# Two of three copies of turned attention probabilities moved from the vector to the scalar engine

## What was changed

The copies of the second and third burst of turned probabilities from PSUM to SBUF are made by the scalar engine, where those of the first burst are made already. They stand at the same places (2 and 5). At place 5 they come, on the scalar engine, after the exponentials of the third score burst (at place 2 it has none); at both places they come ahead of its work for the stages E, C and D. Their event is renamed from `vT` to `rT`, with the same counts.

```diff
--- before.py
+++ after.py
@@ -361,7 +361,7 @@
             E=events("E", xin=1, aG=NE, at=NM, vu=NM, vv=NM, gs=NM, gg=NM, pw2=NM, vmod=1, ays=1, vx=1),
             F=events("F", vz=1, ah=2, vhl=1, aV=4, vV=4, chain=N_CHAIN["F"]),
             B=events("B", xin=1, aq=NP, vk=NP, vnm=4 * NP, aex=8 * NP, vr=3 * NP, gP=4 * NP,
-                     aT=NP, vT=3 * NP, ao=NP),
+                     aT=NP, rT=3 * NP, ao=NP),
             C=events("C", True, vmod=1, ays=2, vx=2, vz=1, ah=1, vlc=1, vlg=1, aex=1, vgt=1, agh=1,
                      vgl=1, vxg=NE, py1=NE, store=16, chain=N_CHAIN["C"]))
 
@@ -381,7 +381,7 @@
             for pair, s in turn_bursts(it_place):
                 for a in range(2):
                     banks.use(f"turn{pair}_{s}_{a}", PT0 + a, "B",
-                              ("B", "aT", pair) if s == 0 else ("B", "vT", 3 * pair + 2 * s - 2),
+                              ("B", "aT", pair) if s == 0 else ("B", "rT", 3 * pair + 2 * s - 2),
                               BESIDE if a == 0 else None)
             for pair, s in score_bursts(it_place):
                 for a in range(2):
@@ -745,6 +745,13 @@
                 src = psum[:, PT0:PT0 + 2, :].rearrange("p h (k c) -> p h k c", c=P)
                 done("B", "aT", act.activation(turned(NT - 1), src, ACT.Copy))
 
+            def b_turned_rest(it, j, s):
+                full(act, it, f"turn{j}_{s}_1")
+                for i in BURSTS[s]:
+                    at, n = tile_column(i), (TILES[i] + 1) * P
+                    src = psum[:, PT0:PT0 + 2, at:at + n].rearrange("p h (k c) -> p h k c", c=P)
+                    done("B", "rT", act.activation(turned(TILES[i]), src, ACT.Copy))
+
             def b_attn(it, j):
                 done("B", "ao", act.activation(attn[j], full(act, it, f"o{j}")
                                                .rearrange("p (t n) -> p t n", t=NT), ACT.Identity,
@@ -796,6 +803,8 @@
                         for pair, s in turn_bursts(p):
                             if s == 0:
                                 b_turned(it, pair)
+                            else:
+                                b_turned_rest(it, pair, s)
                         if j > 1 and t == 0:
                             b_attn(it, j - 2)
                     if runs("E", it):
@@ -1069,14 +1078,6 @@
                 at = (slice(None), j % 2, slice(BURSTS[s][0], BURSTS[s][-1] + 1))
                 done("B", "vr", dve.reciprocal(rden[at], den[at]))
 
-            def b_turned(it, j, s):
-                full(dve, it, f"turn{j}_{s}_1")
-                for i in BURSTS[s]:
-                    at, n = tile_column(i), (TILES[i] + 1) * P
-                    src = psum[:, PT0:PT0 + 2, at:at + n].rearrange("p h (k c) -> p h k c", c=P)
-                    done("B", "vT", dve.tensor_copy(turned(TILES[i]), src))
-
-
             def c_res(it):
                 chain["C"] = Chain(EV["C"]["chain"])
                 src = full(dve, it, "c_res")
@@ -1118,9 +1119,6 @@
                     if runs("B", it):
                         for burst in score_bursts(p):
                             b_max(it, *burst)
-                        for pair, s in turn_bursts(p):
-                            if s > 0:
-                                b_turned(it, pair, s)
                         for burst in score_bursts(p - 2):
                             b_recip(it, *burst)
                     if p and projects(it, p - 1):
@@ -1409,7 +1407,7 @@
                 if k == NT - 1:
                     need(pe, it, "B", "aT", j)
                 else:
-                    need(pe, it, "B", "vT", 3 * j + NT - 2 - k)
+                    need(pe, it, "B", "rT", 3 * j + NT - 2 - k)
                 if j == 0:
                     need(pe, it, "F", "aV", 3, 1)
                     need(pe, it, "F", "vV", 3, 1)
```

## The program it belongs to

```python
qkv = jnp.einsum('bse,ehd->bshd', x, qkv_w) + qkv_b
q, k, v = jnp.split(qkv, 3, axis=-1)
logits = jnp.einsum('bqhd,bkhd->bhqk', q, k)
logits = logits / jnp.sqrt(jnp.asarray(q.shape[-1], logits.dtype))
mask = jnp.tril(jnp.ones((q.shape[1], q.shape[1]), dtype=jnp.bool_))
logits = jnp.where(mask, logits, _large_negative_number(logits.dtype))
probs = jax.nn.softmax(logits, axis=-1)
attn = jnp.einsum('bhqk,bkhd->bqhd', probs, v)
return jnp.einsum('bqhd,hde->bqe', attn, out_w) + out_b
```

## The kernel as it stood

| | |
|---|---|
| time, median of 3 runs | 1872.38 us (1870.82 to 1877.74) |
| time of the profiled execution | 1876.02 us |
| its span | 1874.2 us |
| PE busy | 1503.0 us, 80%, 7281 instructions |
| DVE busy | 1021.1 us, 54%, 2405 instructions |
| ACT busy | 656.4 us, 35%, 1606 instructions |
| POOL busy | 656.2 us, 35%, 526 instructions |
| chain that ended last | PE 64%, DVE 14%, ACT 11%, issue 8% |
| mean granted TensorE clock | 0.883 of full speed |

### Its profile

One profiled execution on the slowest core, in us unless ns is written; L12 is line 12 of the kernel. 1 busy time (PEld: TensorE's weight loads), 2 busy tenths in 40 slices (PEclk: granted clock), 3 DMA queues, 4 the chain that ended last, 5 costly groups with the idle time before them and its releaser, 6 DMA issues.

```text
span 1874.2 us, 23310 instructions
## 1 busy us (share of the span) xinstructions
PE 1503.0 (80%) x7281; PEld 884.2 (47%) x7281; DVE 1021.1 (54%) x2405; ACT 656.4 (35%) x1606; POOL 656.2 (35%) x526
## 2 busy tenths in 40 slices
PE   5977678887888877887888878887888888877775
PEld 4654345544455444544445444454445454544342
DVE  4245565657456555657455565666555564444333
ACT  1102244433334333433334333433434343433231
POOL 1004345614344234523344133532344253512230
PEclk8679799998998889997998879997899999887888
DMA  4210000000000000000000000000000000000000
GB/s 133 72 51 1 1 6 1 1 1 6 1 7 1 7 1 1 6 1 7 1 1 6 7 1 1 6 1 8 1 1 6 1 1 1 7 0 1 0 6 6
DMA packets 20403, 17.17 MB, mean 9 GB/s; under 512 B 5861, under 2 KB 16570, under 8 KB 20154
## 3 DMA queue, kind: packets, MB, share of 16 engines
q1 hardware_dynamic: 20282, 15.59, 2.9%
HBM read 13.49 MB, written 2.10 MB: 8 GB/s over the span
## 4 chain that ended last, share of the span: by engine, by line
PE 64%; DVE 14%; ACT 11%; issue 8%; POOL 1%; SPq 1%; DVEq 0%; DMA 0%; ACTq 0%; POOLq 0%
PE psum L1388 10%; PE psum L1403 9%; PE psum L1420 8%; ACT arena L740 5%; PE psum L1292 5%; PE psum L1347 5%; PE psum L1293 4%; PE psum L1294 4%; PE psum L1447 3%; PE psum L1322 2%; PE psum L1323 2%; PE psum L1432 2%; PE psum L1288 2%; DVE negmax L1064 2%; ACT arena L749 1%
## 5 line engine op out<-in xcount | busy, mean ns | idle before, releaser
L611 POOL TENSOR_TENSOR arena<-arena,rden 128x1024 f32<-128x1024 f32 (+3 forms) x256 | 321.2, 1265 | 832.4 <-DVE rden L1070 832.3
L1064 DVE TENSOR_REDUCE negmax<-psum 128x2 f32<-128x1024 f32 (+3 forms) x256 | 204.9, 821 | 344.9 <-PE psum L1392 343.4
L740 ACT ACTIVATE arena<-psum,negmax 128x512 f32<-128x512 f32 (+3 forms) x512 | 264.5, 528 | 288.0 <-PE psum L1403 193.9
L1388 PE MATMUL psum<-ks,qs 64*128 64x512 f32 (+3 forms) x1024 | 230.1, 535 | 148.2 <-ACT arena L740 122.1
L619 POOL TENSOR_TENSOR tmp_s<-act_t,vg 128x512 f32<-128x512 f32 x128 | 166.8, 1303 | 327.6 <-DVE vg L1012 326.7
L1403 PE MATMUL psum<-ident,arena 128*128 128x128 f32 x1280 | 209.8, 309 | 3.0 <-DVE ks L1058 2.6
L1388 PEld LDWEIGHTS psum<-ks,qs 64*128 64x128 f32 x1024 | 87.2, 203 | 257.9 <-ACT arena L740 149.4
L1420 PE MATMUL psum<-arena 128*64 128x128 f32 (+3 forms) x1024 | 172.7, 461 | 36.0 <-DVE arena L1077 12.9
L1077 DVE COPY arena<-psum 128x768 f32<-128x768 f32 (+2 forms) x192 | 126.3, 686 | 105.4 <-PE psum L1403 103.2
L1403 PEld LDWEIGHTS psum<-ident,arena 128*128 128x128 f32 x1280 | 158.7, 156 | 47.3 <-issue 34.6
L1347 PE MATMUL psum<-vg,w2t 128*128 128x512 f32 x256 | 158.2, 704 | 14.7 <-POOL vg L621 14.7
(11 more groups left out here) (231 smaller groups left out, 2358.2 us busy)
## 6 DMA issues: line engine op xcount, KB each, us to landing
x<-in_L_attn_input_seq SPq DMA_DIRECT2D x8, 256.0 KB, 2.8
arena<-in_L_ffn_w_out SPq DMA_DIRECT2D x2, 1024.0 KB, 5.4
out_x<-arena SPq DMA_DIRECT2D x8, 256.0 KB, 2.3
arena<-in_L_attn_qkv_w SPq DMA_DIRECT2D x1, 1536.0 KB, 7.8
arena<-in_L_ffn_W SPq DMA_DIRECT2D x1, 1024.0 KB, 5.7
wo<-in_L_attn_out_w SPq DMA_DIRECT2D x1, 512.0 KB, 9.5
act_t<-in_L_wmod SPq DMA_DIRECT2D x1, 384.0 KB
vg<-in_L_wmod SPq DMA_DIRECT2D x1, 384.0 KB
```

The lines of the kernel that those rows point to most:

```text
L611: done("B", "gP", pool.tensor_tensor(p, p, rden[:, j % 2, i, :].unsqueeze(2).broadcast_to([P, 2, (TILES[i] + 1) * P]), ALU.mult))
L740: done("B", "aex", act.activation(tile_prob(i)[:, a], tile_scores(i)[:, a], ACT.Exp, bias=negmax[at], accum_out=den[at]))
L1064: done("B", "vnm", dve.reduce_max(negmax[:, j % 2, i, :], tile_scores(i), AX_X, negate=True))
L1388: pe.matmul(dst[a][:, at:at + (q + 1) * P], qs[half[a], j % 2, q * P:(q + 1) * P], ks[half[a], j % 2, 0:(q + 1) * P], start=True, stop=False)
```

## A guess before measuring

TensorE, 80% busy and working in program order, was taken to set the pace. Losses of 32 us and 5 us, less 16 to 20 us back, made about 18 us slower: 1890 us, range 1860 to 1915.

## Measured

New time over old: 1.024, so slower.

The kernel took 1919.82 us (1915.18 to 1925.52) against 1875.06 us before (1870.82 to 1879.53), medians of 4 runs each: a ratio of 1.024, 95% interval 1.0196 to 1.0283, about 45 us slower. The profiled executions differ by 39.2 us of span, 1913.4 against 1874.2; the one of the kernel after is the fastest of its four (1915.18 us).

The account below looks back on a forecast made before the run.

Parts of the forecast that it names:

- the relief of the vector engine: Vector engine freed of about 2 us a pair, on the path mainly in layer norm chains: 16 to 20 us back.
- the late third burst: Third burst's copies behind four exponentials on the scalar engine, delaying values: 0.5 us lost in each of 64 pairs, 32 us.
- Cost of a copy: The 192 moved copies, 686 ns in the mean on the vector engine, would cost much the same on the scalar engine.
- Later exponentials: Scalar engine's exponentials start later while the experts of layer 1 spread their gates: 5 us lost.
- The other side: Vector queue delays TensorE in more pairs, late third copy mostly hidden: about 1855 us; chance 0.19 of over 0.5% faster.

## Looking back

### Why the prediction was wrong

The main cause of the measured loss: the third burst's copies of turned probabilities stand behind four exponentials in the scalar engine's queue and end too late for the products with the values, which TensorE makes two places later (place 7), so it idles there for 52.5 us in place of 12.9. With only these two of a pair's three copies moved, the kernel was as slow as with the whole change (ratio 1.0245 against 1.024); with the same copies on the same engine but ahead of the exponentials it was faster than before (0.9871); with all copies left on the vector engine but the third burst's made to wait there for the exponentials it was slower by 1.93%.

The forecast was 1890 us, 1860 to 1915, slower with a chance of 0.58; the measurement was 1919.82. The direction and the mechanism of the loss held, and the sum was short: 18 us were forecast and 45 measured. Two of its terms were off: the relief of the vector engine, 16 to 20 us, of which the traces show about 3, and the late third burst, 32 us, which measured 44.6.

- **Cost of a copy.** "Much the same" on the scalar engine was forecast for the moved copies: it held, and a little better: 812 ns against 953 for 768 columns, 607 against 690 for 512. The Trainium skill, "VectorE: DVE Perf Modes", section "The TRN2 errata", gives for a copy from PSUM to SBUF, with no faster mode, 172 cycles and one per column at 1.2 GHz on the scalar engine, 120 and one per column at 0.96 GHz on the vector engine. An estimate from that page for 768 columns is 783 and 925 ns; the traces are 3 to 4% above it.
- **The late third burst.** The third burst's copies would come behind the scalar engine's exponentials, and with them the copy of an expert's gate that stands next. Forecast: 0.5 us in each of 64 pairs, 32 us in all. Measured: 39.6 us more idle TensorE ahead of the values, 5.0 us more ahead of the matmul that needs the gate copy's bank (26.8 against 21.8), together 44.6 us or 0.70 us a pair. The mechanism was right and its size too small by 12.6 us: the values waited for these copies in 12 pairs before and in 49 after, both times for about 1.07 us in the mean (12.9 and 52.5 us in all).
- **Later exponentials.** The moved copies would also hold up exponentials; forecast 5 us. Measured, TensorE idle for exponentials at scores of 384 and 256 columns and at the gate spreads of layer 1: 118.3, 4.4 and 17.7 us after, 117.0, 2.2 and 15.8 before, so 5.4 us. That held.
- **The relief of the vector engine.** Forecast: 16 to 20 us back, on the path in the layer norm chains. This is the step that failed. (At 2 us a pair, one or two pairs of each of eight sequences make 16 to 32 us, so the sum took the low end.) TensorE's idle time ahead of the turns of layer 0's norm fell by 3.4 us, before and after:

```profile
L1288 PE MATMUL psum<-ident,zD 128*128 128x128 f32 x96 | 18.0, 320 | 14.5 <-DVE lgC L920 10.0 <-DVE zD L905 4.5
```

```profile
L1286 PE MATMUL psum<-ident,zD 128*128 128x128 f32 x96 | 16.6, 301 | 11.1 <-DVE lgC L929 7.9 <-DVE zD L914 3.2
```

All of TensorE's idle time grew by 48.1 us, nearly the 50.0 of the two losses above, so there is no room for a credit of 16 us. Much of the freed time became waiting. By form, the reciprocal of the third burst's sums, before and after:

```profile
L1070 DVE RECIPROCAL rden<-den 128x4 f32<-128x4 f32 x64 | 11.4, 178 | 23.5 <-ACT arena L740 20.7
```

```profile
L1079 DVE RECIPROCAL rden<-den 128x4 f32<-128x4 f32 x64 | 11.4, 178 | 127.3 <-ACT arena L740 126.4
```

Its idle time grew by 103.8 us, where 70.7 us of third burst copies (44.2 and 26.5) and the waits ahead of them no longer delay the engine: the reciprocal needs the four exponentials, which end no earlier. In the pair with the norm chains, where the vector engine is busy 22.4 of 29.7 us, moving the second burst's copy alone took 0.9 us off, about 7 us over eight sequences at most (the first row of each fence of four windows in the last section). And with both bursts moved and the third's copies ahead of the exponentials, so that the relief is as large and the values hardly wait (4.1 us), TensorE idled for 373.0 us, no less than the 371.2 before. Without this credit the same sum would have been 37 us, and the forecast about 1909 us; what is missing from there to 1919.82 is about what the late third burst was set too low.
- **The other side.** The way to a faster kernel was to be 1855 us, if the third burst's lateness were hidden. It did not happen in the change. With the copies ahead of the exponentials the lateness was gone, and the kernel took 1859.15 us, 1.3% less than before. The one trace of it (1870.64 us, its slowest execution) has no less idle time of TensorE than before, so the traces do not show the relief that this way counted on. Its four executions had a mean granted clock of 0.891 to 0.904, the seven of the kernel before beside it 0.881 to 0.891; the gain goes with a higher clock, and what it comes from is not shown. That its time is near 1855 us may be luck.

### What to carry to other kernels

Before a copy is moved to the less busy engine, look at what stands ahead of it in that engine's queue at that moment, and at how soon its reader comes: here 1.6 us of exponentials stood ahead of copies whose reader had come 1.3 us after their start, and that outweighed all that the vector engine's lower load gave. If the work is moved, put it ahead of what has slack; the order alone, copies ahead of the exponentials in place of behind them, was worth 46.3 us of TensorE's idle time (419.3 against 373.0). Relief of an engine counts only where that engine's next instruction was not about to wait for another one anyway.

### What the runs showed of the hardware

With only the second burst's copy moved the kernel was 1.1% faster than before (ratio 0.9888). This was not expected, and between the two traces it is mostly a gain of TensorE's clock: 25.1 us less busy time for the same 7281 matmuls, 4.6 us less idle time. Stretches of one sequence in the kernel before, each from one first-burst copy to the next: start:end, length, then busy us and instructions of PE, PEld, DVE, ACT and POOL, granted clock, share of DMA, GB/s.

```profile
870.40:900.10 29.70, 22.50 (x111) 14.34 (x111) 22.39 (x72) 9.44 (x24) 10.24 (x9) 0.76 0.00 1
979.00:1000.00 21.00, 17.84 (x99) 10.73 (x98) 12.54 (x26) 9.05 (x24) 10.44 (x9) 0.92 0.05 14
1000.00:1019.50 19.50, 16.69 (x96) 10.66 (x95) 12.86 (x24) 9.08 (x24) 11.51 (x10) 0.91 0.00 1
1019.50:1038.40 18.90, 15.18 (x81) 8.80 (x80) 11.45 (x46) 7.29 (x21) 6.04 (x5) 0.82 0.00 0
```

The same stretches with the second burst's copy moved alone:

```profile
851.80:880.60 28.80, 22.50 (x111) 14.01 (x111) 21.50 (x71) 10.26 (x25) 10.25 (x9) 0.76 0.00 1
959.50:978.80 19.30, 16.14 (x99) 9.71 (x98) 11.53 (x25) 9.84 (x24) 10.04 (x9) 1.00 0.05 15
978.80:996.70 17.90, 15.09 (x96) 9.34 (x96) 11.75 (x23) 9.61 (x24) 11.82 (x11) 1.00 0.00 0
996.70:1013.10 16.40, 12.08 (x81) 6.92 (x81) 10.53 (x45) 7.92 (x22) 6.12 (x5) 1.00 0.01 1
```

In the last three rows TensorE makes the same 99, 96 and 81 matmuls, before at a granted clock of 0.92, 0.91 and 0.82 and in 21.0, 19.5 and 18.9 us, now at 1.00 and in 19.3, 17.9 and 16.4 us. The three stretches save 5.8 us together; TensorE's busy time in them fell by 6.4 (49.7 us before, 43.3 now), its idle time not at all. The first row of each fence is the stretch with the norm chains, at the same clock in both.

The moved copy does not always bring this. In the sixth sequence of the same kernel the three stretches are:

```profile
1377.00:1397.90 20.90, 17.74 (x99) 10.69 (x98) 11.49 (x25) 9.79 (x24) 10.05 (x9) 0.92 0.05 14
1397.90:1417.40 19.50, 16.69 (x96) 10.64 (x96) 11.23 (x23) 9.79 (x25) 11.86 (x11) 0.91 0.00 0
1417.40:1436.30 18.90, 15.14 (x81) 9.04 (x80) 9.97 (x45) 7.99 (x22) 6.04 (x5) 0.82 0.01 1
```

At the clock of the kernel before they take its times again, to 0.1 us, though the vector engine has less to do (11.49 us against 12.54 in the first of them). So in these stretches the whole gain is the clock's.

What TensorE did before its clock fell is the same in both kernels. Its matmuls at the head of the first of these three stretches, before and with the second burst moved:

```profile
982.57 0.92 PE L1388 MATMUL psum<-ks,qs 64*128 64x384 f32 x4 [2.91 <-ACT arena L740]
```

```profile
963.08 0.92 PE L1398 MATMUL psum<-ks,qs 64*128 64x384 f32 x4 [2.91 <-ACT arena L741]
```

It had idled 2.91 us each time. Then, in stretches of 1.5 us right behind, with the granted clock as the number after the busy times, before:

```profile
983.50:985.00 1.50, 1.50 (x11) 1.50 (x8) 0.96 (x1) 0.00 (x0) 1.27 (x1) 0.52 0.00 0
985.00:986.50 1.50, 1.50 (x3) 0.46 (x3) 1.03 (x2) 0.00 (x0) 0.39 (x1) 0.50 0.02 5
```

And with the second burst moved:

```profile
964.00:965.50 1.50, 1.50 (x13) 1.08 (x9) 1.03 (x2) 0.61 (x1) 1.46 (x2) 1.00 0.00 0
965.50:967.00 1.50, 1.25 (x8) 0.83 (x7) 0.58 (x1) 1.22 (x4) 1.50 (x1) 1.00 0.00 0
```

TensorE was busy without a break in the first of each pair of rows, at 0.52 of full speed before, near the lower level of 1.2 GHz, and at the full 2.4 GHz with the copy moved. So one and the same gap was followed by the lower level in one kernel and not in the other. In the sixth sequence of the kernel with the second burst moved it was followed by the lower level too: 2.91 us idle before 1380.52, a granted clock of 0.50 from 1382.0 to 1383.5. The Trainium skill says in "TensorE: Matmul & The Clock Gate", Part 1 ("The HAM clock gate"), that the activity window behind the gate is free-running, not started by the kernel, so that the point of change depends on where in it the first matmul lands; the traces fit that, and no run here shows the window itself. Why the kernel with the moved copy is on the better side more often stays open, and it was not tried. Its four executions had a mean granted clock of 0.887 to 0.899, the seven of the kernel before beside it 0.881 to 0.891; at 0.887 it still took 1867.37 us, against 1881.99 and 1885.06. So the 1.1% should not be put down to less work on the vector engine alone, and how it splits is not shown.
